# A dense layer of linear attention with two head elements stacked on the halves of the partitions, on eight Trainium2 cores

## The diff under test

The four elements 0 to 3 of each head stay on partitions 0 to 63 and elements 4 to 7 go to partitions 64 to 127, each half holding the 64 tokens of one batch, with the two batches side by side in the columns. VectorE then writes four operands `AS[:, i]` of 128 by 128 (both batches' 64 output rows each). TensorE multiplies, for each of the four, the 64 columns of each batch by `dense_w[:, i, :]` into that batch's 64 output partitions. The weights are 4 of 128 by 128, so there is one `dense_weights` in place of two, and half the bytes in `dense_wt`. The normalizer and attention products are made once for each half of the partitions. `centered_w1(0)` moves into the place of `dense_weights(1)`, `centered_w1(1)` moves from behind the dense product to ahead of it, the filler ahead of the normalizer's product (1 of 512 columns) goes, and the one behind the dense product has 5 products in place of 3.

```diff
-IDLE = dict(x1=6, q1T_sb=1, x4=3, x4T=1)
+IDLE = dict(x1=6, x4=5, x4T=1)
...
-B_W1C = (1, 3)
+B_W1C = (0, 1)
...
 TensorE
             pe.wait_ge(M["kvx_sb"], 1)
-            for b in range(NB):
-                pe.matmul(ps[S * b:S * b + S, B_NORM, 0:NH], epsmat[:], mean_cols[:], start=True, stop=False)
-            for b in range(NB):
-                pe.matmul(ps[S * b:S * b + S, B_NORM, 0:NH], epsmat[:], kvx[:, b, D:KVW], start=False, stop=False)
-            for b in range(NB):
-                pe.matmul(ps[S * b:S * b + S, B_ATT, 0:D], epsmat[:], kvx[:, b, 0:D], start=True, stop=False)
-            dense_weights(1)
+            pe.matmul(ps[:, B_NORM, 0:NB * NH], epsmat[:], mean_cols[:], start=True, stop=False)
+            pe.matmul(ps[:, B_NORM, 0:NB * NH], epsmat[:], kvx[:, :, D:KVW], start=False, stop=False)
+            for half_ in range(2):
+                pe.matmul(ps[S * half_:S * half_ + S, B_ATT, 0:NB * S], epsmat[:, 0:S],
+                          kvx[:, :, 0:D].rearrange("p b (h e) -> p b h e", e=HD)[:, :, :, HALF * half_:HALF * half_ + HALF], start=True, stop=False)
+            pe.wait_ge(ld_w1[0], 16)
+            centered_w1(0)
             pe.wait_ge(M["q1n"], 1)
             transpose(bank(B_T), YN[:]).then_inc(F["q1T"], 1)
             centered_row(bank(B_DENSE), m("dense_b"))
-            keep_clock(B_Y[1], "q1T_sb")
             pe.wait_ge(M["q1T_sb"], 1)
-            for b in range(NB):
-                last = pe.matmul(ps[S * b:S * b + S, B_NORM, 0:NH], qT[:, S * b:S * b + S], kvx[:, b, D:KVW], start=False, stop=True)
+            for half_ in range(2):
+                for b in range(NB):
+                    last = pe.matmul(ps[S * half_:S * half_ + S, B_NORM, NH * b:NH * b + NH], qT[:, S * b:S * b + S], kvx[:, b, D:KVW],
+                                     start=False, stop=(b == NB - 1))
             last.then_inc(F["norm"], 1)
-            for b in range(NB):
-                last = pe.matmul(ps[S * b:S * b + S, B_ATT, 0:D], qT[:, S * b:S * b + S], kvx[:, b, 0:D], start=False, stop=True)
+            for half_ in range(2):
+                for b in range(NB):
+                    last = pe.matmul(ps[S * half_:S * half_ + S, B_ATT, S * b:S * b + S], qT[:, S * b:S * b + S], kv_part(b, half_),
+                                     start=False, stop=(b == NB - 1))
             last.then_inc(F["att"], 1)
-            pe.wait_ge(ld_w1[0], 16)
-            centered_w1(0)
+            centered_w1(1)
             pe.wait_ge(M["dense_w_sb"], 1)
-            for e in range(HD):
-                pe.wait_ge(M["att_sb"], e + 1)
-                if e == HALF:
-                    pe.wait_ge(M["dense_w_sb"], 2)
-                last = pe.matmul(bank(B_DENSE), AS[:, e].rearrange("p b h n -> p (b h n)"), dense_w[:, e, :], start=False, stop=(e == HD - 1))
+            for i in range(HALF):
+                pe.wait_ge(M["att_sb"], i + 1)
+                for b in range(NB):
+                    last = pe.matmul(ps[S * b:S * b + S, B_DENSE, 0:D], AS[:, i, b], dense_w[:, i, :], start=False, stop=(i == HALF - 1))
             last.then_inc(F["dense"], 1)
-            centered_w1(1)
             keep_clock(B_R4, "x4")
...
 ScalarE
             a.activation(qT[:], bank(B_T), ACT.Relu, bias=l("lb"), scale=l("lg")).then_inc(M["q1T_sb"], 1)
-            act.wait_ge(F["dense_w"], 2)
-            a.copy(dense_w[:, HALF:HD, :].rearrange("p e d -> p (e d)"), ps[:, B_DW[1], :]).then_inc(M["dense_w_sb"], 1)
-            a.activation(dummy[:, 2:3], one[0:1], ACT.Silu)
             w1_copy(0)
+            a.activation(dummy[:, 2:3], one[0:1], ACT.Silu)
+            w1_copy(1)
             act.wait_ge(F["dense"], 1)
             sum_squares("dense", bank(B_DENSE), eps_dense[:])
-            w1_copy(1)
...
 VectorE
-            link(v.reciprocal(zz[:], bank(B_NORM, NH)))
+            link(v.reciprocal(zz[:], bank(B_NORM, NB * NH)))
...
-            for e in range(HD):
-                v.tensor_tensor(AS[:, e], bank(B_ATT).rearrange("p (h e) -> p e h", e=HD)[:, e].unsqueeze(1).unsqueeze(3).to_broadcast([TOK, NB, NH, NHI]),
+            for i in range(HALF):
+                v.tensor_tensor(AS[:, i].rearrange("p b (h n) -> p (b h) n", n=NHI),
+                                bank(B_ATT).rearrange("p (g i) -> p i g", i=HALF)[:, i].unsqueeze(2).to_broadcast([128, NB * NH, NHI]),
                                 slot_norm[:], ALU.mult).then_inc(M["att_sb"], 1)
...
 host
-    dense = np.tile(np.asarray(L1_xattn_dense_w).T.reshape(D, NH, HD).transpose(0, 2, 1), (1, 1, TOK // NH)).reshape(D, HD * TOK)
+    dense = np.tile(np.asarray(L1_xattn_dense_w).T.reshape(D, NH, HD).transpose(0, 2, 1), (1, 1, S // NH))
+    dense = np.concatenate([dense[:, 0:HALF], dense[:, HALF:HD]], axis=2).reshape(D, HALF * TOK)
```

More of the change, by code:

```diff
@@ L61 @@
 MLP, MLP_W = offsets(("w1", 4 * D), ("w2", 4 * D), ("b1", 4), ("fg", 3), ("fbeta", 3), ("fb", 6), ("dense_b", 1), ("b2", 1))
-LATE, LATE_W = offsets(("wq1_t", D), ("token_slot", NB * NHI), ("same_head", D), ("head_mask", NH), ("lg", 1), ("lb", 1),
+LATE, LATE_W = offsets(("wq1_t", D), ("token_slot", NHI), ("same_head", D), ("head_mask", NH), ("lg", 1), ("lb", 1),
                        ("gate", E), ("lg_rows", D), ("lb_rows", D))
@@ L85 @@
 B_LATE, B_RX, B_PROD = 1, 0, 2
-B_DW = (6, 0)
+B_DW = 6
 B_X2NT = 5
@@ L145, in flamingo @@
         neghalf = sb("neghalf", [128, 1])
-        epsmat = sb("epsmat", [128, S])
-        mean_cols = sb("mean_cols", [128, NH])
+        epsmat = sb("epsmat", [128, 128])
+        mean_cols = sb("mean_cols", [128, NB * NH])
         iota8 = sb("iota8", [128, E])
@@ L178, in flamingo @@
         late2 = sb("late2", [D, 2 * D])
-        dense_wt = sb("dense_wt", [D, HD, TOK])
-        dense_w = sb("dense_w", [TOK, HD, D])
+        dense_wt = sb("dense_wt", [D, HALF, TOK])
+        dense_w = sb("dense_w", [TOK, HALF, D])
         fbsum = sb("fbsum", [D, 1])
@@ L192, in flamingo @@
         kvx = sb("kvx", [D, NB, KVW])
-        zz = sb("zz", [TOK, NH])
-        slot_norm = sb("slot_norm", [TOK, NB, NH, NHI])
-        AS = sb("AS", [TOK, HD, NB, NH, NHI])
+        zz = sb("zz", [128, NB * NH])
+        slot_norm = sb("slot_norm", [128, NB * NH, NHI])
+        AS = sb("AS", [128, HALF, NB, NH * NHI])
         gated_gb = sb("gated_gb", [128, 2, D])
@@ L541, in _, with dense_weights @@
             folded(2, 3).then_inc(F["fold"], 1)
-            def dense_weights(hf):
+            def dense_weights():
                 for i in range(HALF):
-                    last = pe.matmul(ps[:, B_DW[hf], D * i:D * i + D], dense_wt[:, HALF * hf + i, :], center[:], start=True, stop=True)
+                    last = pe.matmul(ps[:, B_DW, D * i:D * i + D], dense_wt[:, i, :], center[:], start=True, stop=True)
                 last.then_inc(F["dense_w"], 1)
@@ L573, in _ @@
             pe.wait_ge(ld["dense"], 16)
-            dense_weights(0)
+            dense_weights()
             pe.wait_ge(M["x2n"], 1)
@@ L618, in _, with centered_w1, kv_part @@
             queries(gT[:, 2, :], odd[:, 2, :], stop=True).then_inc(F["q1"], 1)
+            def centered_w1(u):
+                pe.matmul(ps[:, B_W1C[u], 0:GATE0], center[:], ew1[:, 0, GATE0 * u:GATE0 * u + GATE0], start=True, stop=True).then_inc(F["w1c"], 1)
+            def kv_part(b, half_):
+                return kvx[:, b, 0:D].rearrange("p (h e) -> p h e", e=HD)[:, :, HALF * half_:HALF * half_ + HALF]
             pe.wait_ge(M["kvx_sb"], 1)
-            for b in range(NB):
-                pe.matmul(ps[S * b:S * b + S, B_NORM, 0:NH], epsmat[:], mean_cols[:], start=True, stop=False)
-            for b in range(NB):
-                pe.matmul(ps[S * b:S * b + S, B_NORM, 0:NH], epsmat[:], kvx[:, b, D:KVW], start=False, stop=False)
-            for b in range(NB):
-                pe.matmul(ps[S * b:S * b + S, B_ATT, 0:D], epsmat[:], kvx[:, b, 0:D], start=True, stop=False)
-            dense_weights(1)
+            pe.matmul(ps[:, B_NORM, 0:NB * NH], epsmat[:], mean_cols[:], start=True, stop=False)
[5 more added lines that the diff above has]
+            centered_w1(0)
             pe.wait_ge(M["q1n"], 1)
@@ L630, in _ @@
             centered_row(bank(B_DENSE), m("dense_b"))
-            keep_clock(B_Y[1], "q1T_sb")
             pe.wait_ge(M["q1T_sb"], 1)
-            for b in range(NB):
-                last = pe.matmul(ps[S * b:S * b + S, B_NORM, 0:NH], qT[:, S * b:S * b + S], kvx[:, b, D:KVW], start=False, stop=True)
+            for half_ in range(2):
+                for b in range(NB):
+                    last = pe.matmul(ps[S * half_:S * half_ + S, B_NORM, NH * b:NH * b + NH], qT[:, S * b:S * b + S], kvx[:, b, D:KVW],
+                                     start=False, stop=(b == NB - 1))
             last.then_inc(F["norm"], 1)
-            for b in range(NB):
-                last = pe.matmul(ps[S * b:S * b + S, B_ATT, 0:D], qT[:, S * b:S * b + S], kvx[:, b, 0:D], start=False, stop=True)
+            for half_ in range(2):
```

(33 more changed lines are left out.)

## What the kernel has to compute

```python
def _L1_xattn_ref(q, k, v, mask, wq, wk, wv, ln_gamma, ln_beta, dense_w, dense_b):
    ...
    qh = _split_heads(_layernorm(q @ wq, ln_gamma, ln_beta))
    ...
    q_prime = jax.nn.relu(qh) + EPS_K
    k_prime = (jax.nn.relu(kh) + EPS_K) * em
    vh = vh * em
    kv = jnp.einsum('bhnd,bhne->bhde', k_prime, vh)
    z = 1.0 / (jnp.einsum('bhnd,bhd->bhn', q_prime, k_prime.sum(axis=-2)) + EPS_K)
    att = jnp.einsum('bhnd,bhde,bhn->bhne', q_prime, kv, z)
    att = att.reshape(bsz, -1, D_MODEL)
    out = att @ dense_w + dense_b
    return _layernorm(out, ln_gamma, ln_beta)
...
    x = x + jnp.tanh(g_xattn[1]) * _L1_xattn_ref(_layernorm(x, axis=-1), ctx_1024, ctx_1024, ...)
    x = x + jnp.tanh(g_ffn[1]) * _L1_ffn_ref(_layernorm(x, axis=-1), ...)
```

## Where the time went without the edit

| what | value |
|---|---|
| time, median of 3 runs | 56.41 us (56.01 to 56.50) |
| profiled execution, its own time | 56.51 us |
| its span on the slowest core (core 4) | 54.8 us |
| spans of the other cores | 53.9 to 54.6 us |
| mean granted TensorE clock | 0.996 on core 4, 1.000 on the others |
| busy: PE, PEld, DVE, ACT, POOL | 49.4, 39.3, 27.4, 21.4, 19.7 us |
| chain that ended last, share by engine | PE 69%, ACT 7%, DVE 6%, DMA 4%, POOL 4%, issue 3% |
| `dense_wt` load | 512.0 KB, 8.7 us from issue to landing |

### Its profile

How to read it: one execution, slowest core, us unless ns; L and a number is a source line. 1 busy time by engine, 2 the same in 40 slices (tenths; PEclk the granted TensorE clock), 3 DMA queues, 4 the chain that set the end, 5 groups by cost and what they waited for, 6 DMA issues and landing times.

```text
span 54.8 us, 1228 instructions; the slowest of 8 cores (53.9 to 54.8 us)
## 1 busy us (share of the span) xinstructions
PE 49.4 (90%) x427; PEld 39.3 (72%) x427; DVE 27.4 (50%) x99; ACT 21.4 (39%) x59; POOL 19.7 (36%) x68
## 2 busy tenths in 40 slices
PE   2998999998999979989799999789999999999920
PEld 0344758787897958665467487259999999999910
DVE  2032078388928369601315590644845557438630
ACT  4501130189562634555342983316612430430400
POOL 5747718987001783685012000440676000000000
PEclk9999999999999999999999999999999999999998
DMA  0489889999999999998200000000000000000001
GB/s 0 77 195 165 229 275 318 300 315 275 300 296 331 319 319 340 311 321 232 62 0 0 0 0 0 0 0 0 0 0 12 0 6 0 0 0 0 0 0 48
DMA packets 5638, 6.91 MB, mean 126 GB/s; under 512 B 672, under 2 KB 3872, under 8 KB 5632
## 3 DMA queue, kind: packets, MB, share of 16 engines
q1 hardware_dynamic: 5632, 6.84, 43.3%
HBM read 6.77 MB, written 0.07 MB: 125 GB/s over the span
## 4 chain that ended last, share of the span: by engine, by line
PE 69%; ACT 7%; DVE 6%; DMA 4%; POOL 4%; issue 3%; DVEq 0%; ACTq 0%; POOLq 0%
PE ps L690 16%; PE ps L705 10%; PE ps L399 5%; DMA X<-in_x 4%; POOL rstd L285 4%; PE ps L650 4%; PE ps L664 3%; ACT square L741 3%; PE ps L493 2%; PE ps L522 2%; PE ps L546 2%; PE ps L526 2%; PE ps L458 2%; ACT gT L750 2%; PE ps L551 2%
## 5 line engine op out<-in xcount | busy, mean ns | idle before, releaser
L690 PE MATMUL ps<-XT,ew 128*128 128x128 f32 x76 | 9.7, 276 | 0.0
L690 PEld LDWEIGHTS ps<-XT,ew 128*128 128x128 f32 x76 | 9.0, 192 | 0.0
L705 PE MATMUL ps<-ew,am 128*128 128x128 f32 (+1 forms) x48 | 6.7, 278 | 0.0
L285 POOL TENSOR_TENSOR rstd<-sumsq,neghalf 128x1 f32<-128x1 f32 x5 | 2.8, 553 | 9.9 <-ACT square L741 9.9
L705 PEld LDWEIGHTS ps<-ew,am 128*128 128x128 f32 (+1 forms) x48 | 6.0, 191 | 0.1
L409 PE MATMUL ps<-zeros 128*128 128x512 bf16 x11 | 4.3, 516 | 1.0 <-DVE zeros L852 1.0
L999 DVE TENSOR_TENSOR am<-ps,sg 128x384 f32<-128x384 f32 x4 | 2.2, 557 | 3.1 <-PE ps L690 2.9
L285 POOL TENSOR_TENSOR rstd<-mv,neghalf 128x1 f32<-128x1 f32 x5 | 2.8, 558 | 2.2 <-DVE mv L834 2.2
L850 DVE TENSOR_TENSOR YN<-ps,rstd 128x128 f32<-128x128 f32 x3 | 0.9, 292 | 4.5 <-POOL rstd L285 4.5
L409 PEld LDWEIGHTS ps<-zeros 128*128 128x128 bf16 x11 | 1.3, 125 | 2.6 <-issue 1.3
L990 DVE SCALAR_TENSOR_TENSOR X<-ps,wexp,X 128x128 f32<-128x128 f32 x8 | 2.8, 345 | 0.7 <-PE ps L705 0.3
(11 more groups left out here) (225 smaller groups left out, 109.4 us busy)
## 6 DMA issues: line engine op xcount, KB each, us to landing
ew<-in_w SPq DMA_DIRECT2D x4, 384.0 KB, 8.9
ew<-in_w SPq DMA_DIRECT2D x4, 320.0 KB, 7.9
ew<-in_w SPq DMA_DIRECT2D x8, 128.0 KB, 6.2
mlp<-in_mlp SPq DMA_DIRECT2D x1, 521.0 KB, 6.6
dense_wt<-in_dense SPq DMA_DIRECT2D x1, 512.0 KB, 8.7
qw<-in_qw SPq DMA_DIRECT2D x1, 384.0 KB, 5.0
ew<-in_w SPq DMA_DIRECT2D x8, 48.0 KB, 7.5
late<-in_late SPq DMA_DIRECT2D x1, 273.0 KB, 7.4
```

What stands on the lines that cost most here:

```text
L285: return g.tensor_tensor(power(name)[0], src, exponent[:], ALU.pow)
L690: last = pe.matmul(dst, ew1[:, e // 2, at:at + 128], XT[:], start=True, stop=True)
L705: last = pe.matmul(ps[:, B_OE + e % 2, 0:D], am[0:kn_, e % 2, j, :], ew2[0:kn_, e, j, :], start=(i == 0), stop=(i == NCHUNK - 1))
```

## Forecast, written ahead of the run

One chain, rectified queries through normalizer and attention products to TensorE's dense product, was taken to bound the kernel. 0.8 us less 0.13, about 0.67 us, takes 56.41 to 55.75 us, range 55.3 to 56.4.

## Measured

The edit saved 1.1% of the run time.

The kernel with the change takes 55.81 us (median), the one before 56.41 us. The ratio is 0.9885 with a 95% interval of 0.9869 to 0.9901, so 0.56 to 0.74 us less. Each median is of 15 runs, and the ratio leaves out the few slow ones, which came 1.4 to 5.1 us above the median. The profiled execution took 55.80 us with a span of 54.1 us on core 4. The spans of the cores are 53.3 to 54.1 us and their granted clocks 0.996 to 1.000, so the clock has no part in the difference.

What follows compares the result with a forecast made beforehand.

Steps and rivals of the forecast that it cites:

- main mechanism: Dense product on TensorE: half-width operands cut it by 0.8 us, and any time taken from the chain should reach the end.
- two terms of the sum: Around the dense product: 0.8 us less for the dense product itself, 0.13 us more for the normalizer's added instructions.
- What bounds the kernel: Rectified queries to dense product: one chain on which everything later waits; the experts behind are a closed row of TensorE work.
- the smaller load: Load of the dense weights: it and the dropped copy lie off the chain; dropping the second weight group gains nearly nothing.
- The size of that term: Dense product: sixteen half-width instructions take 1.04 us, with the tail about 1.25 us in place of 2.04, 0.8 us less.
- VectorE kept just ahead: Operands of the dense product: VectorE needs 4 x 0.21 us and still just keeps ahead of TensorE.
- Half width: Dense product: half-width instructions go at the attention product's rate, where four of that shape take only 0.26 us.
- The terms on the other side: Normalizer's product: eight instructions in place of four, charged 0.1 to 0.15 us against the gain.
- What the dense product waits for: Ahead of the dense product: the expert weights' product, 0.84 us, stands there in both versions and delays its start as before.
- The other side: Dense product without overlap keeps 2.04 us, added instructions cost 0.13, clock falls in the wait behind: 57.3 us; slower, chance 0.08.

## Review

### Why the prediction was right

The prediction was 55.75 us for a measured 55.81, with the range 55.3 to 56.4. The main mechanism was right: the dense product gets shorter, and the time won reaches the end. One step beside it failed, the one on what the dense product waits for, and two terms of the sum were each off by about 0.1 us, in opposite directions. That the number came so near is in part luck.

**What bounds the kernel.** The prediction put the whole stretch on one chain from the rectified queries to the dense product, and said that time taken from it reaches the end. It does. From the sum of squares behind the dense product to the first product of the experts the trace shows 4.44 us in both kernels, and from the start of the rectification to that sum of squares 3.97 us before and 3.28 us after. These 0.69 us account for the measured gain (ratio 0.9885, interval 0.9869 to 0.9901, so 0.56 to 0.74 us).

**The main cause.** The dense product has four stacked operands of 128 columns in place of eight, so TensorE has half the work in it. It fell from 2.04 us to 1.11 us on the chain of waits. With everything of the change except this packing, the kernel took 56.57 us beside 56.47 us for the one before, and the dense product stood at 2.04 us again. So the smaller load (256 KB in place of 512), the group of weights and the copy that went, and the moved products and fillers brought nothing, as the prediction had it.

**The size of that term.** The prediction charged a half-width instruction with 0.065 us, a quarter of the 0.26 us that four take in the attention product, added a tail of 0.2 us, and came to 1.25 us, 0.8 us less than before. The row took 1.11 us, 0.93 us less. It shows (1.09 - 0.27)/15 = 0.054 us from one instruction to the next, and (2.02 - 0.28)/15 = 0.116 us at full width (0.27 and 0.28 are the duration of one instruction). The 0.065 us are too much: the 0.26 us run from the end of the normalizer's row to the end of the attention row, and an instruction of the first, of 16 columns, takes 0.21 us while one of the second, of 128, takes 0.27, so 0.06 of the 0.26 us are that difference and not the rate. The whole attention row is 0.42 us long in the timeline, which gives (0.42 - 0.27)/3 = 0.05 us an instruction, near what the dense row shows. VectorE kept just ahead, as predicted: an operand each 0.20 us for four instructions of 0.054 us.

**Half width.** The prediction leaned on the halves overlapping. They do: with both batches' products written to the same half of the partitions for three of the four operands, instructions of the same form took 1.74 us in place of 1.11. The twelve for one half came nearly at the full-width rate, so a half-width instruction is not shorter by itself (that they also add to one place of PSUM was not tested apart). But the overlap only makes up for the splitting. With four full-width products, eight instructions, the dense product took 1.14 us and the kernel 55.77 us beside 56.47 before. What the change gains is the halved number of stacked columns, 4 x 128 in place of 8 x 128.

The Trainium skill says in "TensorE: Matmul & The Clock Gate", section "Part 3: Packing small matmuls — row/col tiling", that matmuls at different tile positions run at the same time in one array. The trace agrees: 1.11 us on two halves, 1.74 us with 12 of the 16 instructions on one half. The Trainium skill's "TensorEngine Tiling (Array Packing)", section "Theoretical Speedup", puts the gain for a dimension of 64 at up to 2x, and the two rates here, 0.116 and 0.054 us, stand at about that.

**The terms on the other side.** The prediction charged 0.10 to 0.15 us for the added instructions of the normalizer's product. That row grew by 0.13 us, from 0.29 to 0.42. What it left out is the reciprocal, which now reads 32 columns of PSUM in place of 16 and took 0.36 us in place of 0.26. Together they make the first operand, and with it the dense product, start 0.23 us later, where the prediction had 0.13.

**What the dense product waits for.** The prediction said that the product of expert weights ahead of it, 0.84 us, delays its start as before. This step failed. With that product moved behind the dense product of the changed kernel, the start stayed at 2.14 us behind that of the rectification and the kernel took 55.74 us: it is VectorE's chain of reciprocal, `slot_norm` and first operand that sets it. In both kernels the dense product starts 0.44 us behind the start of VectorE's first operand. In the kernel before, the product of expert weights ended at that moment too (30.88 + 0.84 = 31.72 us, the dense product started at 31.73), so its trace alone could not tell the two apart. In the changed kernel that product ended 0.09 us ahead of the dense product's start (31.77 and 31.86 us). That is why the reciprocal's 0.10 us counted in full.

**The other side.** The way to a slower kernel was a dense product whose halves take turns, with a lower granted clock in the wait behind it. Its first half is what products on one half of the partitions do (1.74 us with 12 of 16 there), but in the change neighbouring products lie on different halves. Its second half did not come: the granted clock reads 1.00 in that wait on all eight cores, and on core 4 on through the experts, though TensorE had 1.15 us of work in the 1.6 us of the wait in place of 1.25. Its sum does not come out either: 56.41 + 0.13 and half of 2 us are 57.5 us, not 57.3.

### What to carry to other kernels

Where a product has operands that are zero in most places, count the operand columns that TensorE must hold, and look for a free half of the contraction to stack on: eight operands to four took 0.93 us off a 2.04 us product. Splitting the columns of one product between the two halves of the output cost nothing here (1.11 us split, 1.14 us whole), as neighbouring instructions went to different halves. When two waits end within 0.1 us of each other, price both: the one that the chain names may be removed without any effect, as 0.84 us of TensorE work was here.

### What the runs showed of the hardware

- Half-width float32 instructions that alternate in pairs between the two halves of the output partitions came each 0.054 us on average over the row, full-width ones each 0.116 us. On one half they start 0.109 us apart, whether the other half works beside it or not, and full-width ones 0.112 us (but for the first gap of a row). With 12 of 16 instructions on one half the row had (1.71 - 0.27)/15 = 0.096 us on average.
- Behind the last full-width instruction of the dense product the product of expert weights, full-width too, started 0.11 us later on all eight cores (the kernel before). Behind the last half-width one it started 0.20 us later on all eight (the changed kernel with that product put behind the dense product). So a step of about 0.09 us shows where half-width instructions are followed by full-width ones. Here it fell into a wait and cost the kernel nothing.
- A reciprocal of 128x32 out of PSUM took 0.36 us and one of 128x16 took 0.26 us, so 16 more columns cost 0.1 us.
- From the end of VectorE's first operand to the first instruction of the dense product a pause of 0.14 us shows where nothing else stood ahead (31.73 to 31.86 us, with the product of expert weights behind the dense product).
